# First propagate stage: e split into halves in its own layout and turned by transposing DMAs

**Trace summary.** How to read it: one execution, slowest core, us unless ns; L and a number is a source line. 1 busy time by engine, 2 the same in 40 slices (tenths; PEclk the granted TensorE clock), 3 DMA queues, 4 the chain that set the end, 5 groups by cost and what they waited for, 6 DMA issues and landing times. The chain is left out here.

```text
span 1527.2 us, 21878 instructions
## 1 busy us (share of the span) xinstructions
PE 1401.0 (92%) x7355; PEld 698.5 (46%) x7355; DVE 1131.0 (74%) x2955; ACT 644.6 (42%) x932; POOL 580.4 (38%) x1304
## 2 busy tenths in 40 slices
PE   5778989999999998899999999999998999995586
PEld 3553445445544443344445444544543444442442
DVE  4555668888889842459999999989756666767794
ACT  4553443444344222583764675452444122222233
POOL 2223304313431300164267666862441323322881
PEclk9999999999999999999999999999999999998798
DMA  4322855353535306012111211132440443331661
GB/s 147 97 98 82 288 195 186 125 177 134 183 128 173 118 21 252 31 49 106 59 45 70 97 56 69 70 138 98 146 185 10 164 152 132 148 136 55 181 203 57
DMA packets 54569, 185.59 MB, mean 122 GB/s; under 512 B 7090, under 2 KB 7090, under 8 KB 41524
## 3 DMA queue, kind: packets, MB, share of 16 engines
q1 hardware_dynamic: 42644, 156.36, 28.9%
q0 software_dynamic: 3840, 12.98, 3.0%
q10 hardware_dynamic: 7968, 14.81, 2.6%
HBM read 136.29 MB, written 47.84 MB: 121 GB/s over the span
## 5 line engine op out<-in xcount | busy, mean ns | idle before, releaser
L986 POOL TENSOR_SCALAR p_table<-p_table 128x2 f32<-128x2 f32 x16 | 14.3, 894 | 307.0 <-ACT room L963 306.3
L1152 DVE MAX8 p_cand<-p_below 128x8 f32<-128x64 f32 (+1 forms) x832 | 121.4, 225 | 2.8
L171 PE MATMUL l_all<-room,panel 128*128 128x512 f16 x256 | 97.7, 382 | 4.5 <-PEq L96 4.5
L171 PE MATMUL n_all<-xa,room 128*128 128x512 f16 x256 | 97.0, 379 | 1.6 <-ACT n_h L1584 1.6
L172 PE MATMUL l_all<-room,panel 128*128 128x512 f16 x256 | 97.7, 382 | 0.0
L173 PE MATMUL l_all<-room,panel 128*128 128x512 f16 x256 | 97.5, 381 | 0.0
L171 PE MATMUL n_all<-xv,panel 128*128 128x512 f16 x256 | 97.5, 381 | 0.0
L172 PE MATMUL n_all<-xv,panel 128*128 128x512 f16 x256 | 97.3, 380 | 0.0
L173 PE MATMUL n_all<-xv,panel 128*128 128x512 f16 x256 | 97.3, 380 | 0.0
L172 PE MATMUL n_all<-xa,room 128*128 128x512 f16 x256 | 97.0, 379 | 0.0
L173 PE MATMUL n_all<-xa,room 128*128 128x512 f16 x256 | 97.0, 379 | 0.0
(11 more groups left out here) (406 smaller groups left out, 3699.0 us busy)
## 6 DMA issues: line engine op xcount, KB each, us to landing
panel<-panels SPq DMA_DIRECT2D x32, 1024.0 KB, 4.8
room<-in_adj SPq DMA_DIRECT2D x20, 1024.0 KB, 7.5
room<-in_adj_panels SPq DMA_DIRECT2D x16, 1024.0 KB, 6.4
panels<-panel SPq DMA_DIRECT2D x16, 1024.0 KB, 9.2
near<-in_adj SPq DMA_DIRECT2D x8, 1024.0 KB, 6.9
table<-l_row ACTq DMA_DIRECT2D x16, 264.0 KB, 2.1
panel<-in_x SPq DMA_DIRECT2D x16, 256.0 KB, 3.7
hu<-n_hu ACTq DMA_DIRECT2D x16, 256.0 KB, 2.3
```

What stands on the lines that cost most here:

```text
L171: pe.matmul(out, ah, bh, start=start and i == 0, stop=False)
L986: pool.tensor_scalar(v["goal"], v["total"], P_TOP, None, ALU.mult)
L1152: dve.max(self.cand[:, b, g], self.below[:, b, g * self.width:min(N, (g + 1) * self.width)])
```

**Timings so far.**

- median of three runs: 1527.36 us (1525.95 to 1530.25)
- the profiled execution: its own time: 1531.5 us
- the profiled execution: span: 1527.2 us, mean granted TensorE clock 0.977
- PE, DVE, ACT, POOL busy, share of the span: 92%, 74%, 42%, 38%
- the stage's turns of e on TensorE (L1442): from 191.8 to 556.7 us
- 350 to 400 us: PE, DVE, ACT, POOL busy: 49.69, 43.11, 20.56, 15.38 us
- 350 to 400 us: granted clock, DMA share, GB/s: 1.00, 0.46, 158
- 500 to 550 us: PE, DVE, ACT, POOL busy: 49.11, 39.59, 10.82, 10.68 us
- 550 to 600 us: PE, DVE, ACT, POOL busy: 43.27, 11.53, 11.67, 0.10 us

**Computes.**

```python
def _adj_from_feats(Xa, W1, W2, W3):
    logits = (Xa @ W1) @ W2 @ (Xa @ W3).T / TAU
    # softmax over each row, of the largest entries that hold P_TOP = 0.9 of its sum
    ...
    return jax.nn.softmax(masked, axis=1)
R = S / jnp.clip(S.sum(axis=1, keepdims=True), 1e-12)
for s in range(STEPS):
    A = _adj_from_feats(Xa, W1, W2, W3)
    Xf = R @ Xf
    Xa = A @ Xa
    Z = Z + (Xf @ U1s[s] + Xa @ U2s[s])
```

**Patch.** e is no longer turned in fp32. ScalarE casts the cut e (128x2048) to its high half and GpSimd subtracts for the low half, both in e's own layout in a new tile `eh`. One transposing DMA for each tile, issued from ScalarE's queue, turns both halves (1 MB) into `et`. The transposes on TensorE, the four `e_split` casts on ScalarE and the four `low_e` subtractions on VectorE go away. To make room for `eh`, `below`, `turned` and the split of a become single buffers; so `cut_below` of the second tile comes after the first tile's `gather_top`.

```diff
@@ -1138,18 +1138,18 @@
         dve.tensor_scalar(self.val["neg_max"][:, par, b:b + 1], self.val["row_max"][:, par, b:b + 1], -L, math.log(SE),
                           ALU.mult, ALU.add).then_inc(self.max_done, 1)
 
-    def cut_below(self, dve, p):
+    def cut_below(self, dve, p, tiles=(0, 1)):
         par = p % self.E
         dve.wait_ge(self.searched, p + 1)
-        for b in range(2):
+        for b in tiles:
             i = (2 * p + b) % (2 * self.E)
-            dve.scalar_tensor_tensor(out=self.below[:, b], in0=self.e[:, i], scalar=self.val["t"][:, par, b:b + 1], in1=self.e[:, i],
+            dve.scalar_tensor_tensor(out=self.below[:, 0 if self.first else b], in0=self.e[:, i], scalar=self.val["t"][:, par, b:b + 1], in1=self.e[:, i],
                                      op0=ALU.is_lt, op1=ALU.mult, accum_out=self.val["under"][:, par, b:b + 1])
 
     def gather_top(self, dve, b):
         dve.drain()
         for g in range(self.segs):
-            dve.max(self.cand[:, b, g], self.below[:, b, g * self.width:min(N, (g + 1) * self.width)])
+            dve.max(self.cand[:, b, g], self.below[:, 0 if self.first else b, g * self.width:min(N, (g + 1) * self.width)])
 
...
         u10 = sb("u10", [P, 2, DC, D], F16)
-        split = {k: u10[:, i].rearrange("p (b a) n -> p b a n", b=2) for i, k in enumerate("ra")}
+        split_r, split_a = u10[:, 0].rearrange("p (b a) n -> p b a n", b=2), u10[:, 1, 0:2]
+        turned = u10[:, 1, 2:4].rearrange("p a n -> p (a n)")
         h = sb("h", [P, 2, D])
         out32 = {k: h[:, i] for i, k in enumerate("ra")}
-        turned = sb("turned", [P, 2, 8 * P], F16)
-        raw13 = turned[:, 0].bitcast(F32).rearrange("p (i c n) -> p i c n", i=2, c=DC)
-        raw2 = sb("raw2", [P, 1, P])
+        spare = panel[:, 1].rearrange("p a j n -> p (a j n)").bitcast(F32)
+        raw13 = spare[:, 0:2 * DC * DA].rearrange("p (i c n) -> p i c n", i=2, c=DC)
+        raw2 = spare[:, 2 * DC * DA:2 * DC * DA + P].rearrange("p (c n) -> p c n", c=1)
         qs, hu = sb("qs", [P, 2, P], F16), sb("hu", [P, 2, D])
         stats, moments, parts = sb("stats", [P, 2, 6]), sb("moments", [P, 2, 2]), sb("parts", [P, 2, 4])
         row_sum = sb("row_sum", [P, 2, 2])
+        eh = sb("eh", [P, 2, 2, N], F16)
         everything = m.ps("n_all", [P, 8 * 512], F32, ctx)
         banks = [everything[:, 512 * i:512 * i + 512] for i in range(8)]
...
@@ -1422,36 +1424,21 @@
                         pe.wait_ge(k_low, T)
                         pe.wait_ge(v_low, T)
                     wait(pe, sel.e_made, t)
-                    if t >= 4:
-                        pe.wait_ge(e_low, 4 * ((t & ~1) - 2))
+                    wait(pe, e_low, t - 3)
                     for c in range(4):
                         q, chunk = m.qw[:, t * P:(t + 1) * P], slice(512 * c, 512 * c + 512)
                         pe.matmul(ps_l[:, chunk], q, m.k_high[:, chunk], start=True, stop=False)
                         last = pe.matmul(ps_l[:, chunk], q, m.k_low[:, chunk], start=False, stop=True)
                     last.then_inc(sel.logits, 1)
 
-                def turn_e(t):
-
-                    pe.wait_ge(sel.cut, t + 1)
-                    pe.wait_ge(sel.e_made, min(T, (t & ~1) + 4))
-                    for c in range(4):
-                        if t % 2:
-                            pe.wait_ge(e_low, 4 * (t - 1) + c + 1)
-                        for j in range(4):
-                            k = 4 * c + j
-                            last = pe.transpose(ps_l[:, k * P:(k + 1) * P], e[:, t % 4, k * P:(k + 1) * P], m.ident32[:, :])
-                        last.then_inc(turned_e, 1)
-
                 def attend(t):
                     b = t % 2
                     if t == 0:
                         pe.wait_ge(hu_made, T - 1)
                     wait(pe, a_read, t)
-                    for c in range(4):
-                        pe.wait_ge(e_low, 4 * t + c + 1)
-                        pairs = [((et[:, b, 0, j], et[:, b, 1, j]), (xa[:, j, 0], xa[:, j, 1])) for j in range(4 * c, 4 * c + 4)]
-                        last = product(pe, ps_a, pairs, start=c == 0, stop=c == 3)
-                    last.then_inc(a_ready, 1)
+                    pe.wait_ge(e_turned[b], 16 * (t // 2 + 1))
+                    pairs = [((et[:, b, 0, j], et[:, b, 1, j]), (xa[:, j, 0], xa[:, j, 1])) for j in range(T)]
+                    product(pe, ps_a, pairs).then_inc(a_ready, 1)
 
...
@@ -1495,11 +1482,9 @@
                 for p in range(1, G):
                     t, q = 2 * p, 2 * (p + 1)
                     ahead = q < T
-                    turn_e(t - 2)
                     rows(t, 0)
                     if p > 1:
                         finish(t - 3)
-                    turn_e(t - 1)
                     rows(t, 1)
                     if ahead:
                         logits_of(q)
@@ -1510,9 +1495,7 @@
                     rows(t + 1, 0)
                     finish(t - 2)
                     rows(t + 1, 1)
-                turn_e(T - 2)
                 finish(T - 3)
-                turn_e(T - 1)
                 attend(T - 2)
...
@@ -1551,12 +1534,17 @@
                     act.wait_ge(hu_made, t + 1)
                     act.dma_start(m.hu[t], hu[:, b]).then_inc(hu_stored[b], 16)
 
-                def e_split(t, c):
-                    act.wait_ge(turned_e, 4 * t + c + 1)
-                    if c == 0:
-                        wait(act, a_ready, t - 1)
-                    act.copy(et[:, t % 2, 0, 4 * c:4 * c + 4].rearrange("p j n -> p (j n)"),
-                             ps_l[:, 512 * c:512 * c + 512]).then_inc(e_high, 1)
+                def high_e(t):
+                    act.wait_ge(sel.cut, t + 1)
+                    wait(act, e_turned[t % 2], 16 * (t // 2))
+                    act.copy(eh[:, t % 2, 0], e[:, t % 4]).then_inc(e_high, 1)
+
+                def turn_e(t):
+                    b = t % 2
+                    act.wait_ge(e_low, t + 1)
+                    wait(act, a_ready, t - 1)
+                    act.dma_start_transpose(et[:, b].rearrange("p a j n -> p (a j) n"),
+                                            eh[:, b].rearrange("p a n -> p (a n)")).then_inc(e_turned[b], 16)
 
                 def panel_split(t):
...
@@ -1584,16 +1572,15 @@
                     act.activation(out32["a"], ps_a, ACT.Copy,
                                    scale=sel.val["inv"][:, (t // 2) % 2, b:b + 1]).then_inc(a_read, 1)
                     act.wait_ge(a_read, t + 1)
-                    wait(act, turn_ready, t - 1)
-                    act.copy(split["a"][:, b, 0], out32["a"]).then_inc(high["a"], 1)
+                    wait(act, turn_ready, t)
+                    act.copy(split_a[:, 0], out32["a"]).then_inc(high["a"], 1)
 
                 def finish(t):
-                    b = t % 2
-                    wait(act, turned_stored[b], 16 * (t // 2))
+                    wait(act, turned_stored, 16 * t)
                     act.wait_ge(turn_ready, t + 1)
-                    act.copy(turned[:, b].bitcast(F32), banks[7]).then_inc(turn_read, 1)
+                    act.copy(turned.bitcast(F32), banks[7]).then_inc(turn_read, 1)
                     act.wait_ge(turn_read, t + 1)
-                    act.dma_start(m.turned[XA1][t], turned[:, b]).then_inc(turned_stored[b], 16)
+                    act.dma_start(m.turned[XA1][t], turned).then_inc(turned_stored, 16)
 
                 act.wait_ge(raw13_loaded, 32)
...
@@ -1644,17 +1631,18 @@
                     t, q = 2 * p, 2 * (p + 1)
                     ahead = 4 <= q < T
                     if p:
-                        for c in range(4):
-                            e_split(t - 2, c)
+                        high_e(t - 2)
+                        high_e(t - 1)
                         high_r(t - 1)
                         panel_split(t + 1)
                     if p > 1:
                         finish(t - 3)
                     if p:
-                        for c in range(4):
-                            e_split(t - 1, c)
+                        turn_e(t - 2)
                     if p < G - 1:
                         sum_row(t + 2)
+                    if p:
+                        turn_e(t - 1)
                     if ahead:
                         sel.exponential(act, q)
                     high_r(t)
@@ -1669,18 +1657,17 @@
                     if p:
                         take_a(t - 1)
                         finish(t - 2)
-                for c in range(4):
-                    e_split(T - 2, c)
+                high_e(T - 2)
+                high_e(T - 1)
                 high_r(T - 1)
                 finish(T - 3)
-                for c in range(4):
-                    e_split(T - 1, c)
+                turn_e(T - 2)
+                turn_e(T - 1)
                 take_a(T - 2)
                 take_a(T - 1)
                 finish(T - 2)
                 finish(T - 1)
-                for b in range(2):
```

(83 more changed lines are left out.)

**Outcome.** The edit cost 3.3% of the run time.

| | before | after |
|---|---|---|
| median | 1528.8 us | 1582.6 us |
| lowest to highest | 1525.95 to 1532.27 us | 1574.68 to 1628.34 us |
| ratio to before, 95% interval | | 1.0329 [1.0289, 1.0369] |
| span of the profiled execution | 1527.2 us | 1626.5 us |
| granted TensorE clock, mean | 0.977 | 0.943 |

The change makes the kernel slower by 3.3%. Four executions of each kernel went into the medians. The one of the kernel after that was profiled, 1628.34 us, lies above the others (1574.68 to 1582.96 us), and a second profile took 1636.32 us: their rows show where the time goes, but these executions are 45 us and more longer than the timed ones, so their waits are likely longer too.

A forecast was written before the change was run, and what follows sets the result against it. TensorE was taken as the bound, busy 49.7 of 50 us. Of 4.6 us saved a period 2.5 us were taken off, leaving 7 x 2.1 = 15 us: 1512 us, between 1490 and 1556 us.

The forecast's parts named there:

- What TensorE is rid of: In the changed stage, two fp32 turns and a wait leave TensorE: about 4.6 us a pair, 32 us over seven periods.
- The landing, "7 to 14 us": The turning DMA's 1 MB write was allowed 7 to 14 us to land; plain transfers of that size took 7.5 us.
- the chain from the cut to the product with `xa`: Cast 1.9, subtraction 4.6, DMA 10: 16.5 us, against about 13 us of other TensorE work; TensorE stands some 2 us.
- The strongest way to the other side: Turning DMA takes about 20 us beside panel traffic, TensorE stands 8 us a period, about 1555 us; slower by over 0.3%: chance 0.33.
- the last pair: The eighth pair, at the stage's end, has nothing to hide behind and gains nothing.
- GpSimd and VectorE in each other's way: GpSimd's 9 us of low halves may cost VectorE its freed 5 us; 2.5 us a period taken off in all.

**Why the prediction was wrong.**

The main cause of the measured outcome, 1582.6 us where 1512 us was forecast, is the time that the turning DMA takes to land while SyncE's transfers are under way. With a plain copy of the same 1 MB in its place the kernel took 1532.7 us. (That kernel leaves out the turn, and ScalarE copies `xa` instead of the scaled product, so that later stages get tame numbers.) Keeping SyncE's transfers away from the turning DMA gave back half of the loss: 1554.0 us.

- **What TensorE is rid of: about right.** The prediction took 4.6 us a pair off it, 32 us in all. With the DMA made plain and GpSimd's low halves cut to 16 of 2048 columns the round of a pair fell from 50.9 to 47.0 us, 3.9 us of the 4.6, and the kernel took 1505 us (the lower two of four executions).
- **The landing, "7 to 14 us": the step that failed.** The sum took 10 us of it for the chain from the cut to the product with `xa`, from plain transfers of that size, which took 7.5 us, and got a stand of 2 us for TensorE. The turning DMA landed in a median of 21.5 us in the profile, and TensorE stood 17 us in a typical pair. The other terms of the chain held: in the pair at 384 us the first turning DMA was issued 7.2 us after the end of the second cut, where 6.5 us was reckoned, and TensorE's other work lasted 12.9 us from there, where 13 us and 1 us ahead of them were reckoned; the landing took 22.9 us. The profiled execution was 45 us and more slower than the timed ones. In the one profile with the turning DMAs in place beside all of SyncE's transfers that is as fast as the timed executions of its kernel (GpSimd's low halves cut short, 1589.5 us) the landing was 13.2 us in the median, and TensorE stood 8 us in a typical pair. With SyncE's transfers held back the turning DMA had the DMA engines to itself and landed in 6.7 us, so it wasn't slow by itself but in company: the plain transfers move 4.8 KB a packet, the turning one 0.25 KB. In 12 us of common traffic 604 packets of one and 608 of the other were served, 2.89 MB against 0.15 MB. The Trainium skill ("DMA: Bandwidth & Descriptors", section "Queues, rings and completion order") says that each DMA engine goes round the queues it has work for, one packet at a time; the equal packet counts agree. That it is the packet size, and not another trait of the turning DMA, that loses to the other queue is argued from these counts and not shown: no run changed the size alone.
- **The strongest way to the other side** was this very one, with 20 us of landing, but priced at 8 us of stand a pair and 1555 us. By the prediction's own chain that price is too low: 1.9 + 4.6 + 20 us against 14 us is a stand of 12.5 us, and with 4.6 us saved and seven pairs about 1583 us, beyond the 1556 us at which the range ended. That this meets the measured 1582.6 us is luck in part, as it left out what hangs on the late landing. After a stand of 17 us TensorE's granted clock is 0.50, that is 1.2 GHz: 14 matmuls take 5.9 us that take 3.0 us at 2.4 GHz, 2.9 us more a pair. And the last pair, which the sum put at nothing, isn't free: from its last cut to the last store it took 39.7 us before, 54.0 us in the profile after, and still 45.4 us with the plain copy.
- **Half of the loss stays even when the landing is short.** With SyncE's transfers held back until the turns had landed the kernel took 1553.95 us; with the turns put ahead of them in SyncE's own queue, 1550.5 us. Of the 3.3% over before, such an order gives back 1.6 to 1.7 points, and 1.3 to 1.5 points more separate it from the plain copy (0.2% over before). With SyncE waiting VectorE also stands longer for the panels (55.9 us in the stage, 36.4 us before), and in both TensorE still stands 41 to 44 us for the turns, against 21 us with the plain copy; how this part is shared between the two was not isolated. Nor was it isolated what part of the first half came from TensorE's stand and what part from ScalarE's queue, which the second turning DMA of a pair held for 18.9 us: both went away together.
- **GpSimd and VectorE in each other's way: named, but priced too low.** The prediction said that the 5 us freed on VectorE might be gone, and took 2.5 us a pair off for this and the stand together. They were gone to the last: the two subtractions took 10.15 us, and beside them two VectorE operations took 4.19 and 4.55 us instead of 2.29 and 0.68 us, 5.8 us more a round against 5.0 us freed. With the copy plain the round is 51.9 us, 1.0 us longer than before where 2.1 us less was forecast, and VectorE waits only 5.4 us of it; that cancels TensorE's gain (1532.7 us). So the forecast of 1512 us would have been missed by some 20 us even with a landing of 5.8 us. Cutting the subtractions to 16 columns there gave a round of 47.0 us and 1505 us; cutting them with the turning DMAs in place gave 1590.4 us, so they aren't what made the change slow. The Trainium skill ("SBUF — State Buffer", section "Terms") calls it a port pair that VectorE and GpSimd lock for a whole instruction. The trace agrees: VectorE's second operation, which takes 0.68 us alone, ended 0.55 us after GpSimd's second subtraction.

**What to carry to other kernels.**

Price a DMA of small packets in the company it will have, not alone: find in the timeline what the other queues move in the microseconds after its issue, and count on one of its packets for each of theirs (608 for 604 here). Where a busy engine waits for a DMA, look for slack first: here TensorE ran out of other work 5.8 us after the first turning DMA was issued. Price the rival by the same chain as the forecast: here a landing of 20 us was given 8 us of stand where the chain gives 12.5 us. And before a full-width operation goes to GpSimd, look for VectorE operations on SBUF beside it; the time freed on VectorE may be taken back by the stretch.

**What the runs showed of the hardware that was not expected.**

- A turning DMA of 1 MB mostly held the queue that issued it for 4.7 to 4.9 us with no other traffic ahead of it, from ScalarE as from SyncE. With SyncE's transfers issued just ahead of it (GpSimd's low halves short) it held it for 11.7 to 11.8 us in five pairs, and behind another turning DMA that landed late for 15.9 to 21.0 us. A plain one of 1 MB held it for 0.47 us.
- The same turning DMA landed in 6.7 us with the other queue quiet, and in up to 29.5 us with it busy.
- The changed kernel took 1628.34 and 1636.32 us when profiled and 1574.68 to 1582.96 us when timed; the kernel with the plain copy 1533.65 us profiled, 0.4 us above the highest of its timed runs (1528.62 to 1533.24 us). The other kernels with turning DMAs were not slower when profiled (1549.13, 1556.0 and 1589.54 us, 1.7 us at most above their other runs), so the cause stays open.
